# Value products of two attentions in four 32-column tiles instead of two 64-column tiles

**Profile.** How to read it: one execution, slowest core, us unless ns; L and a number is a source line. 1 busy time by engine, 2 the same in 40 slices (tenths; PEclk the granted TensorE clock), 3 DMA queues, 4 the chain that set the end, 5 groups by cost and what they waited for, 6 DMA issues and landing times.

```text
span 941.1 us, 26449 instructions
## 1 busy us (share of the span) xinstructions
PE 816.2 (87%) x9293; PEld 683.3 (73%) x9293; DVE 688.9 (73%) x1900; ACT 617.2 (66%) x1228; POOL 581.5 (62%) x657
## 2 busy tenths in 40 slices
PE   4789999989999999999999986898989999999900
PEld 3567788777777777777777765687879898989800
DVE  2236677988988988988978897667757777777645
ACT  3567797797788788788787665553336666666600
POOL 5356365877877867967966776424716666665710
PEclk9799999999999999999999988899999999999955
DMA  9101111021022021021021200501103333333289
GB/s 247 37 19 29 47 47 47 25 58 58 24 58 58 25 61 55 24 64 55 23 65 54 64 26 24 157 16 50 40 23 92 89 89 93 91 88 87 70 237 298
DMA packets 92413, 66.25 MB, mean 70 GB/s; under 512 B 8943, under 2 KB 84472, under 8 KB 92288
## 3 DMA queue, kind: packets, MB, share of 16 engines
q1 hardware_dynamic: 75424, 43.46, 17.1%
q0 software_dynamic: 8416, 16.93, 5.4%
q10 hardware_dynamic: 8448, 4.20, 1.5%
HBM read 42.44 MB, written 22.56 MB: 69 GB/s over the span
## 4 chain that ended last, share of the span: by engine, by line
PE 44%; DVE 34%; ACT 8%; issue 7%; DMA 3%; POOL 2%; SPq 2%; POOLq 0%; ACTq 0%; DVEq 0%
PE pair_x L778 7%; PE bank L796 6%; DVE mx L1309 6%; DVE Ex L1313 5%; PE pair_y L778 3%; DVE c_t L1374 3%; PE bank L533 2%; PE bank L695 2%; DMA Kblk<-mixed 2%; PE pair_y L683 2%; PE pair_x L683 2%; PE bank L455 2%; PE pair_x L608 2%; PE pair_x L514 2%; PE bank L764 2%
## 5 line engine op out<-in xcount | busy, mean ns | idle before, releaser
L1215 POOL DMA_INDIRECT mixed<-f_y,f_x x135 | 131.3, 973 | 89.8 <-issue 61.4
L1137 POOL DMA_INDIRECT routed<-c_row,c_idx x128 | 136.9, 1069 | 40.7 <-issue 40.7
L1094 POOL TENSOR_TENSOR Qblk<-qT,con 128x512 f32<-128x512 f32 x64 | 66.9, 1051 | 63.8 <-DVE qT L1269 63.5
L796 PEld LDWEIGHTS bank<-Qblk,Am 128*128 128x128 f32 x540 | 79.5, 190 | 13.5 <-issue 2.3
L625 PEld LDWEIGHTS bank<-Cblk,ExT 128*64 128x64 f32 x2048 | 65.7, 139 | 27.3 <-issue 18.1
L1309 DVE TENSOR_REDUCE mx<-pair_y 128x16 f32<-128x1024 f32 x64 | 78.1, 1220 | 9.8 <-PE pair_y L594 8.9
L608 PE MATMUL pair_x<-con,Ex 128*128 128x128 f32 x512 | 70.4, 281 | 14.3 <-ACT Am L892 11.8
L796 PE MATMUL bank<-Qblk,Am 128*128 x540 | 82.2, 275 | 0.2 <-DVE Am L1562 0.2
L608 PEld LDWEIGHTS pair_x<-con,Ex 128*128 128x128 f32 x512 | 56.2, 143 | 34.6 <-issue 31.6
L929 ACT COPY ExT<-pair_x 128x1024 f32<-128x1024 f32 x64 | 64.4, 1006 | 25.7 <-PE pair_x L608 25.3
L1313 DVE TENSOR_TENSOR Ex<-pair_y,mx 128x1024 f32<-128x1024 f32 x64 | 78.4, 1225 | 2.2
(11 more groups left out here) (212 smaller groups left out, 2223.9 us busy)
## 6 DMA issues: line engine op xcount, KB each, us to landing
f_x<-routed SPq DMA_DIRECT2D x135, 65.0 KB, 1.9
ctxD<-in_ctx SPq DMA_DIRECT2D x32, 256.0 KB, 4.0
ctxP<-in_ctx SPq DMA_DIRECT2D x16, 256.0 KB, 2.9
maskB<-in_mask_BxS_if SPq DMA_DIRECT2D x16, 256.0 KB, 4.1
Cblk<-mixed SPq DMA_DIRECT2D x16, 256.0 KB, 5.6
Kblk<-mixed SPq DMA_DIRECT2D x16, 256.0 KB, 6.0
block_out<-X ACTq DMA_DIRECT2D x16, 256.0 KB, 5.8
mixed<-f_y,f_x POOLq DMA_INDIRECT x135, 2.3
```

What stands on the lines that cost most here:

```text
L796: ins = pe.matmul(banks[F_O[n % 2]][:, 0:D], f_hT[:, u % 3, c * P:(c + 1) * P], wdn[:, bass.ds(e, 1), c, :].rearrange("p o d -> p (o d)"), ...
L1094: return pool.tensor_tensor(dst[:, j, :, :, :], both.to_broadcast([P, 2, RH, T]), rows, ALU.mult)
L1137: pool.indirect_dma_start(routed[:, :], bass.IndirectOffsetOnAxis(ap=c_idx[:, par, t, n:n + 1], axis=0), c_row[:, par, t, n, :], None, bou ...
L1215: pool.indirect_dma_start(mixed[:, :], bass.IndirectOffsetOnAxis(ap=f_x[:, u, D + 1:D + 2].bitcast(I32), axis=0), f_y[:, u, :], None, boun ...
```

**Starting point.**

- median of three runs: 942.29 us (939.54 to 942.96)
- profiled execution: 942.9 us, span 941.1 us
- TensorE matmuls busy: 816.2 us, 87%, 9,293 records
- TensorE weight loads busy: 683.3 us, 73%, 9,293 records
- VectorE busy: 688.9 us, 73%
- ScalarE busy: 617.2 us, 66%
- GpSimd busy: 581.5 us, 62%
- mean granted TensorE clock: 0.95

**Task.**

```python
# attention A, per head: y_t = sum_{u<=t} (q_t . k_u) v_u / sum_{u<=t} (q_t . k_u)
q, k = _phi(_rope(q, k))            # phi(x) = elu(x) + 1
KV = KV + k_t[..., :, None] * v_t[..., None, :]
num = jnp.einsum('bhd,bhde->bhe', q_t, KV)
den = jnp.maximum(jnp.einsum('bhd,bhd->bh', q_t, K_sum), EPS)
...
# attention B: softmax over the context
attn = jax.nn.softmax(jnp.einsum('bhqd,bhkd->bhqk', Q, K) * scale, axis=-1)
context = jnp.einsum('bhqk,bhkd->bhqd', attn, V)
...
x = x + _L0_attn_ref(_layernorm(x), Wq, Wk, Wv, Wo)
x = x + _L0_xattn_ref(_layernorm(x), ctx, ctx, mask)
x = x + _L0_ffn_ref(_layernorm(x), ...)
```

**Patch.** Each stationary operand of 64 queries is cut into two of 32, at queries 0 and 32. Each half writes its own 32 PSUM partitions, so that a pair's products go to four column tiles of the array in turn instead of two. There are twice as many matmuls and weight loads in the two functions; the moving operands, the results and the waits are the same.

```diff
+TQ = T // 2
+QUARTERS = [(s, q) for s in range(2) for q in (0, TQ)]
...
                 for r in range(R):
-                    for s in range(2):
-                        ins = pe.matmul(num[s * T:(s + 1) * T, r // RH, :, r % RH, :], Am[:, j % 2, r // RH, s, r % RH, :],
+                    for s, q in QUARTERS:
+                        ins = pe.matmul(num[s * T + q:s * T + q + TQ, r // RH, :, r % RH, :],
+                                        Am[:, j % 2, r // RH, s, r % RH, q:q + TQ],
                                         Vblk[:, par, 2 * j + s, r, :, :], start=True, stop=True)
                 ins.then_inc(S["a_av"], 1)
...
-                    for s in range(2):
-                        ins = pe.matmul(banks[B_O][s * T:(s + 1) * T, at:at + 2 * E9], ExT[:, j % 2, s, 2 * i + r, c, :],
+                    for s, q in QUARTERS:
+                        ins = pe.matmul(banks[B_O][s * T + q:s * T + q + TQ, at:at + 2 * E9],
+                                        ExT[:, j % 2, s, 2 * i + r, c, q:q + TQ],
                                         Cblk[:, par, 2 * j + s, i, c, r, :, :].rearrange("p q e -> p (q e)"),
                                         start=True, stop=True)
                 ins.then_inc(S["b_av"], 1)
```

**Forecast.** It saw no engine far ahead in the attention stage (TensorE busy 410.5 of 450 us, VectorE 388.6). Letting 1.2 of 3.2 us saved a step reach the end, about 20 us over 16 groups, it predicted 922 us, 900 to 1,000.

**Effect.** Run time went down by 1.1%.

The kernel after takes 930.99 us (median of seven runs, 930.87 to 937.74), against 942.96 us before (median of seven, 939.54 to 945.98): 12 us less by the medians. The ratio is 0.9893, 95% interval 0.9867 to 0.9918, which is 10 us less (7.7 to 12.5). Ratios here leave out runs more than 1.5% above the fastest of their kernel, medians do not. The profiled execution took 932.12 us, span 930.3 us.

The account below looks back on a forecast made before the run.

Parts of the forecast that it names:

- The block's new length: Attention value block: four 32-column tiles side by side, 10 ns a record, 64 records in 0.64 us, 0.40 us less.
- The way to the other side: Attention value blocks: records no closer than about 25 ns, block 1.6 us, kernel about 1,000 us; slower 0.30.
- The share that reaches the end: Attention steps: 1.2 of TensorE's 3.2 us saved a step shortens the kernel, about 20 us over 16 groups.

Follow-up runs that it names:

- run 4: Not a label, but words of "having run 4 us"; the execution meant: four tiles only in the full steps, edited against the kernel after, 942.65 us, ratio 0.9989.

**Why the prediction had the right sign and too large a size.**

**The main cause.** The kernel is 12 us faster (930.99 against 942.96 us) because 32 of its 128 product blocks (a block is one pair's value product in one attention) lie in the first five steps, while the pipeline fills and TensorE is the limit; the other 96 bring nothing. With four tiles in those 32 blocks alone the kernel took 936.25 us, against 943.41 us before in the runs beside it; with four tiles in the other 96 alone it took 942.65 us, no gain (ratio to before 0.9989, 0.9974 to 1.0004). With the 32 blocks done twice, two tiles each, it took 968.16 us against 942.45, 22 to 26 us more for 33 us of added TensorE work. A part of the 12 us is not the blocks' own work but the clock: in the traces TensorE ran 2 us of the fill at 1.2 GHz after the change and 13 us before, and whether the change brought that is not shown.

**The block's new length: right.** The prediction scaled the pace per tile from 64 and 128 columns, 65 and 115 ns, to 40 ns at 32 columns, and took four tiles to work side by side: 10 ns a record, 0.64 us a block. The trace has 10.5 ns on average and 0.67 us, against 1.04 us before. TensorE's busy time fell by 47.3 us, where 51 us were forecast. The Trainium skill, "TensorEngine Tiling (Array Packing)", section "Key Properties", says that different tiles can load weights and multiply in parallel; this trace agrees, since twice as many records take 0.64 of the time.

**The way to the other side: did not happen.** It was that records cannot follow each other faster than 25 ns whatever their tile, taken for the closest spacing in the old trace, which would have given about 1,000 us. The 25 ns are of records that use the whole array. The old trace has closer ones: in its two-tile blocks the two records of a pair start 6 to 7 ns apart, and the next pair some 52 ns behind. With four tiles records follow at 10.5 ns on average. The Trainium skill, "TensorE: Matmul & The Clock Gate", section "Wait — 56ns, not 53.3ns?", gives a floor of about 25 ns from start to start however few columns move; the trace shows 10.5 ns on average across four tiles, so here the measurement decides.

**The share that reaches the end: the step that failed.** The prediction let 1.2 of the 3.2 us that TensorE saves in a step reach the end in each of 16 groups, 20 us, because VectorE is busy only some 30 of 34.5 us. In the full steps none of it did: they last 34.58 us before and after. VectorE's idle time was read as slack that a faster TensorE could close, and it is not. VectorE is busy 30.7 us of a full step; of the other 3.9 us, 2.3 us is one wait inside its queue, and the rest pauses of at most 0.05 us between instructions. The wait goes from VectorE's own routing sums (`c_base`) through eight transposes on TensorE, which write the PSUM bank that those sums read, and a clipping and an exponential on ScalarE back to VectorE; no product block lies on it:

```profile
322.97 0.33 PE L477 MATMUL bank<-con,rot 128*128 128x128 f32 x1 [0.46 <-DVE c_base L1407]
```

This line, from TensorE's timeline of the kernel after, is the start of those transposes, released by VectorE's `c_base`. So a full step is VectorE's queue with its own round trip in it: 34.58 us before and after, with every VectorE instruction at the same place within 0.03 us. TensorE's saving became idle time. Its waits for ScalarE's normalised rows over four full steps show the greater part of it (line, released by; us in all, times, longest), first before, then after:

```profile
PE bank L636 <- ACT c_row L831: 1.2, 4, 0.3
```

```profile
PE bank L640 <- ACT c_row L835: 8.0, 4, 2.0
```

That VectorE's queue held the step was tested: with 4.2 us a step taken off it (the maximum over one score of each row instead of 64) the full step fell to 32.99 us. It fell to that with two tiles and with four alike, and the kernels took 925.34 and 911.64 us, some 13 us apart. So there too the shorter blocks paid only in the fill. That the step fell by 1.6 and not 4.2 us has one reason in VectorE's queue itself: with four tiles its busy time fell by only 2.1 us, since other short instructions took longer beside GpSimd operations. The round that sets the shortened step with four tiles, over VectorE, GpSimd, ScalarE and TensorE, holds no product block either.

**What the prediction did not see: the fill is another regime.** It took a share of the saving from the full steps and multiplied it by 16 groups. So the right sign is in part luck: the gain was forecast for the full steps, where none came, and came from the fill, which the prediction did not set apart. In the filling steps VectorE's queue is not yet full (busy 27% of the first step and 83% of the fifth), and TensorE, busy 96% of steps 3 to 5 and more, is the limit there. Busy times of steps 3 to 5, first before (76 to 173 us), then with four tiles in the full steps alone (73 to 169 us), then after (70 to 162 us); columns are length, matmul, weight load, VectorE, ScalarE, GpSimd, clock:

```profile
76.00:173.00 97.00, 94.51 (x1350) 76.84 (x1348) 70.30 (x189) 78.88 (x130) 52.89 (x59) 0.99 0.13 36
```

```profile
73.00:169.00 96.00, 93.52 (x1352) 76.37 (x1352) 70.57 (x190) 79.17 (x132) 53.28 (x60) 1.00 0.13 36
```

```profile
70.00:162.00 92.00, 85.41 (x2090) 68.14 (x2090) 70.69 (x190) 79.20 (x133) 53.35 (x60) 1.00 0.14 39
```

TensorE is busy 97% of the first two stretches and VectorE 72 to 74%. The second and the third differ in the tiles alone, at a clock of 1.00 in both: there 8.1 us of saved work shorten three steps by 4.2 us. In the middle of the kernel (150 to 600 us), TensorE is 91% busy and VectorE 86%, and nothing comes through. TensorE's share is above 90% in both regimes; which wait ends last is not the same.

**What stays open.** Between the traces before and after, the fill differs by 11.5 us. Of that, 4.2 us go with the clock: with the same two-tile code in the fill another execution was that much shorter, having run 4 us of it at 1.2 GHz and not 13 us. The kernel after ran 2 us of it there. With half of the 2.7 us between these two put down to the clock as well, as in that pair, an estimated 6 to 7 us are left for the shorter blocks and 4 to 6 us for the clock. Whether the change itself brought the higher clock is open: the traces with four tiles in the fill had 2, 2 and 6 us of it at 1.2 GHz, those with two tiles 13, 13 and 4 us, and with the blocks doubled 12 us. How the 12 us between the medians divide is not known more closely than that.

**What to carry to other kernels.**

With few moving columns (8 to 18 here) the pace followed the columns of the stationary operand, 115, 65 and 42 ns per tile for 128, 64 and 32 of them, and cutting 64 to 32 columns in four column tiles gave 64 records in 0.67 us where 32 took 1.04 us. Before crediting such a saving, compare the start times of the next engine's whole queue over a few periods: when it is one unbroken sequence with a round trip of its own, a shorter block elsewhere becomes idle time, even if that block's engine is 91% busy. Count the filling steps of a software pipeline apart from the full ones, because another engine may be the limit there.

**What the runs showed of the hardware that was not expected.**

**Half clock without cost.** With four tiles in the full steps TensorE's granted clock fell to 1.2 GHz now and then (first at 180, 214 and 248 us in the trace of the kernel after, each of these within 1.3 us of the end of a wait of 2.0 us for ScalarE's normalised rows; not behind every such wait); from 150 to 450 us the mean granted clock is 0.98, and 1.00 before. No full step grew by it: 34.57 to 34.60 us. In the fill, where TensorE is the limit, two executions of the same two-tile code differ by 4.2 us, with 13 us of it at 1.2 GHz in the longer and 4 us in the shorter.

**A short VectorE operation that takes 2.6 us.** In VectorE's and GpSimd's timelines of the kernel after:

```profile
130.51 0.19 DVE L1378 TENSOR_TENSOR c_t<-c_p,c_m 128x32 f32<-128x32 f32 x1
...
301.88 2.60 DVE L1378 TENSOR_TENSOR c_t<-c_p,c_m 128x32 f32<-128x32 f32 x1
...
537.77 1.00 DVE L1378 TENSOR_TENSOR c_t<-c_p,c_m 128x32 f32<-128x32 f32 x1
```

```profile
302.35 1.08 POOL L1098 TENSOR_TENSOR Qblk<-qT,con 128x512 f32<-128x512 f32 x1
303.35 1.07 POOL L1098 TENSOR_TENSOR Kblk<-ctxT,con 128x512 f32<-128x512 f32 x1
...
537.66 1.05 POOL L1098 TENSOR_TENSOR Kblk<-ctxT,con 128x512 f32<-128x512 f32 x1
```

The same product takes 2.60, 1.00 and 0.19 us. At 301.88 it begins 0.47 us ahead of two GpSimd products and ends at 304.48, 0.06 us after the second; at 537.77 it lies beside one of them and ends 0.06 us after it; at 130.51 GpSimd is idle. It takes about 2.6 us in VectorE's queue in every full step and counts as busy time. The Trainium skill, "GPSIMD Engine Reference", section "Specifications", says that GpSimd's SBUF interfaces contend with VectorE instructions that read two SBUF inputs; these rows agree with it. So does the kernel with VectorE's maximum cut short, whose instructions fall elsewhere in time: there the product `c_hit` lies beside such a GpSimd operation, ends 0.08 us after it and takes 0.81 us, against 0.22 us in the kernel after. No run was made to test this alone.
